# Selective scan of a vision block: scans in place from a constant initial state, with the carry multiplied in by GpSimd

## The diff under test

The decays are written straight into `h`, and the scan runs in place there. From the second tile on the initial state of every scan is the constant 1.0: GpSimd first puts, for eight states in one instruction, the last column of the tile before times the first token's decay (`fade`) into the first column, and ScalarE writes only the columns behind it. ScalarE makes `fade` with two small activations per tile. The product of delta and x is on VectorE in all directions, straight from PSUM, with x loaded in token order. The scalings by B that remain are shared out anew: GpSimd makes 3 in a tile of direction 0 and 4 in each other direction, ScalarE 36, 38, 36 and 36 (before: 37, 40, 37 and 37; GpSimd 8 in direction 1 alone), and the rest come from diagonals on TensorE, now in direction 1 too.

```diff
-    shared = lambda k: k == 1
-    on_pool = lambda k, n, j: shared(k) and n % SHARE == SHARE - 1 and j == SUBS_ACT - 1
-    second_diagonal = lambda k, n: not shared(k) and n % GROUP != 0 and n != 6
-    scaled_subs = lambda k, n: SUBS_ACT - 1 if second_diagonal(k, n) else SUBS_ACT
+    CARRIED = D_STATE // 2
+    CARRY_AT = {5: 0, 0: 1}
+    WHOLE = {0: (0, 1, 4, 6, 8, 12, 15), 1: (0, 1, 2, 4, 6, 8, 10, 12, 14, 15),
+             2: (0, 3, 4, 6, 8, 10, 12, 14), 3: (0, 3, 4, 6, 8, 10, 12, 14)}
+    POOLED = {0: (4, 8, 12), 1: (2, 6, 10, 14), 2: (0, 4, 6, 10), 3: (0, 4, 6, 10)}
+    on_pool = lambda k, n, j: n in POOLED[k] and j == SUBS_ACT - 1
+    scaled_subs = lambda k, n: SUBS_ACT if n in WHOLE[k] else SUBS_ACT - 1
...
-        da = m.sb("s_da", [P, NDA, HALVES, T])
+        fade = m.sb("s_fade", [P, HALVES, D_STATE])
...
-            elif stage == "dx":
-                e.wait_ge(S["turnd"], n)
-                e.copy(flat(dx[:, s]), flat(pr[:, :, :])).then_inc(S["dx"], 1)
+            elif stage == "fade" and tile.t:
+                e.wait_ge(S["delta"], n)
+                if n >= 2:
+                    e.wait_ge(S["carry"], 2 * (n - 1))
+                for half in range(HALVES):
+                    last = e.activation(fade[:, half, :], wts[k]["a_neg"][:, half, :], ACT.Exp,
+                                        scale=delta[:, s, half, first_token(k):first_token(k) + 1])
+                last.then_inc(S["fade"], 1)
...
-                e.tensor_tensor(e1(s), delta[:, s], xc[:, s], ALU.mult).then_inc(S["doubled"], 1)
...
         PLAN_BACK = {
             "PE": {2: "dts", 9: "turnd"},
-            "ACT": {3: "exp", 4: "log", 10: "dx"},
-            "DVE": {5: "delta"},
-            "POOL": {3: "double"},
+            "ACT": {3: "exp", 5: "log", 7: "fade"},
+            "DVE": {6: "delta", 10: "dx"},
         }
...
-                        if i >= NDA:
-                            scanned(e, i - NDA, HALVES - 1)
+                        if g >= 1 and n % CARRIED == 0:
+                            e.wait_ge(S["carry"], 2 * (g - 1) + n // CARRIED + 1)
                         for half in range(HALVES):
-                            last = e.activation(da[:, i % NDA, half, :], delta[:, g % 2, half, :], ACT.Exp,
+                            last = e.activation(h[:, n, half, later(g)], delta[:, g % 2, half, later(g)], ACT.Exp,
                                                 scale=wts[k]["a_neg"][:, half, n:n + 1])
...
-                        if g >= 1:
-                            multiplied(e, i - D_STATE)
+                        if g and n % CARRIED == 0:
+                            e.wait_ge(S["carry"], 2 * (g - 1) + n // CARRIED + 1)
...
-                            first = h[:, n, half, last_token:last_token + 1] if g else 0.0
-                            last = e.tensor_tensor_scan(h[:, n, half, flow], da[:, i % NDA, half, flow], db[:, i % NDB, half, flow],
-                                                        first, ALU.mult, ALU.add)
+                            last = e.tensor_tensor_scan(h[:, n, half, flow], h[:, n, half, flow], db[:, i % NDB, half, flow],
+                                                        1.0 if g else 0.0, ALU.mult, ALU.add)
...
+                    def carry(g, part):
+
+                        if not 1 <= g < TILES:
+                            return
+                        states = slice(part * CARRIED, (part + 1) * CARRIED)
+                        if part == 0:
+                            e.wait_ge(S["fade"], g)
+                        e.wait_ge(S["h"], HALVES * ((g - 1) * D_STATE + (part + 1) * CARRIED))
+                        multiplied(e, (g - 1) * D_STATE + (part + 1) * CARRIED - 1)
+                        e.tensor_tensor(h[:, states, :, first_token(k)], h[:, states, :, last_token],
+                                        fade[:, :, states].rearrange("p a n -> p n a"), ALU.mult).then_inc(S["carry"], 1)
...
+                        g, pair = divmod(p, D_STATE // TOGETHER)
+                        if pair in CARRY_AT:
+                            carry(g if CARRY_AT[pair] else g + 1, CARRY_AT[pair])
                         product(p)
```

More of the change, by code:

```diff
@@ L865, in scans_phase @@
     CGROUPS = D_STATE // GROUP
-    NDA, NDXB, NDB = 3, 3, 2
+    NDXB, NDB = 3, 2
     TOGETHER, GROUPS_KEPT = 2, 3
@@ L871, in scans_phase @@
     SKIP = {2: 0, 3: 1}
-    ADDED = {1: (5, 9), 2: (8, 11), 3: (8, 11)}
-    SKIPPED = 2
-    SHARE = 2
+    ADDED = {1: (5, 9), 2: (7, 11), 3: (7, 11)}
+    SKIPPED = 1
+    CARRIED = D_STATE // 2
+    DIAGONALS = 2
+    CARRY_AT = {5: 0, 0: 1}
     CSLOTS = 3
@@ L878, in scans_phase @@
     turned_in = lambda k: k == 1
-    shared = lambda k: k == 1
-    on_pool = lambda k, n, j: shared(k) and n % SHARE == SHARE - 1 and j == SUBS_ACT - 1
-    second_diagonal = lambda k, n: not shared(k) and n % GROUP != 0 and n != 6
-    scaled_subs = lambda k, n: SUBS_ACT - 1 if second_diagonal(k, n) else SUBS_ACT
-    diagonals = lambda k: 1 if shared(k) else 2
+    WHOLE = {0: (0, 1, 4, 6, 8, 12, 15), 1: (0, 1, 2, 4, 6, 8, 10, 12, 14, 15),
[3 more added lines that the diff above has]
+    scaled_subs = lambda k, n: SUBS_ACT if n in WHOLE[k] else SUBS_ACT - 1
+    pooled_to = lambda k, i: i // D_STATE * len(POOLED[k]) + sum(n < i % D_STATE for n in POOLED[k])
     c_rows, dt_rows, b_rows, b_tokens = kept_rows
-    Tile = namedtuple("Tile", "d t s n own turns lines lows doubled")
+    Tile = namedtuple("Tile", "d t s n own turns lines lows")
     with ExitStack() as stack:
@@ L925, in scans_phase @@
                           "xst0 xst1 xld0 xld1 lowld btl0 btl1 bkeep "
-                          "turned xc proj low turnb btok dts exped log delta doubled turnd dx "
+                          "turned xc proj low turnb btok dts exped log delta fade carry turnd dx "
                           "scaled scaled_pool db da zero zeroed bstore bl0 bl1 bl2 bl3 h prod summed_first summed skipped added y0 y1")
@@ L960, in store_b @@
         def store_b(e, d, t, s):
-            for i in range(diagonals(d)):
+            for i in range(DIAGONALS):
                 there = b_diag[s, i].rearrange("(j m) -> j m", m=D_STATE * P + 1)[:, 0:D_STATE * P]
@@ L969, in store_b, with load_b @@
                 e.dma_start(there, rows, allow_slow_non_contiguous=True).then_inc(S["bstore"], DMA)
-        def load_b(e, d, s, q):
+        def load_b(e, s, q):
             states = slice(q * GROUP, (q + 1) * GROUP)
@@ L974, in load_b @@
             e.dma_start(bdiag[:, states, :], there[0][:, states, :]).then_inc(S[f"bl{q}"], DMA)
-            if diagonals(d) == 2:
-                states = slice(q * GROUP + 1, (q + 1) * GROUP)
-                e.dma_start(bdiag2[:, q], there[1][:, states, :]).then_inc(S[f"bl{q}"], DMA)
+            states = slice(q * GROUP + 1, (q + 1) * GROUP)
+            e.dma_start(bdiag2[:, q], there[1][:, states, :]).then_inc(S[f"bl{q}"], DMA)
         def c_slot(k, j):
@@ L1032, in prepare_pe @@
                 e.wait_ge(S["delta"], n)
[L1033 to L1037, removed]
                 for j in range(SUBS):
@@ L1040, in prepare_pe, with first_token @@
                         at = (j % 2) * D_INNER + half * P
-                        last = e.transpose(pr[:, j // 2, at:at + P], source[:, half, j * P:(j + 1) * P], const["eye"][:, :])
+                        last = e.transpose(pr[:, j // 2, at:at + P], delta[:, s, half, j * P:(j + 1) * P], const["eye"][:, :])
                 last.then_inc(S["turnd"], 1)
+        def first_token(k):
+            return T - 1 if backwards(k) else 0
         def consumed(e, k, n):
@@ L1047, in consumed @@
                 e.wait_ge(S["scaled"], (n - 1) * D_STATE)
-                if shared(k):
-                    e.wait_ge(S["scaled_pool"], (n - 1) * D_STATE // SHARE)
+                e.wait_ge(S["scaled_pool"], pooled_to(k, (n - 1) * D_STATE))
         def prepare_act(e, k, tile, stage):
@@ L1062, in prepare_act @@
                     e.wait_ge(S["cstore"], 3 * DMA * (n - 1))
-                    e.wait_ge(S["bstore"], diagonals(k) * DMA * (n - 1))
+                    e.wait_ge(S["bstore"], DIAGONALS * DMA * (n - 1))
                 e.activation(low[:, :], pr[0:ROWS_ALL, 0, :], ACT.Identity, bias=const["one_row"][:, 0:1]).then_inc(S["low"], 1)
@@ L1098, in prepare_dve @@
                 e.tensor_tensor(flat(dx[:, s]), flat(pr[:, :, :]), flat(xt[:, s]), ALU.mult).then_inc(S["dx"], 1)
[L1100 to L1104, removed]
-                e.tensor_tensor(e1(s), delta[:, s], xc[:, s], ALU.mult).then_inc(S["doubled"], 1)
         PLAN_KEPT = {
             "PE": {-2: "proj0", 0: "proj1", 3: "turnb", 5: "dts", 11: "turnd"},
-            "ACT": {1: "low", 6: "exp", 7: "log", 12: "dx"},
-            "DVE": {4: "btok", 8: "delta"},
-            "POOL": {4: "double"},
+            "ACT": {1: "low", 6: "exp", 7: "log", 9: "fade"},
+            "DVE": {4: "btok", 8: "delta", 12: "dx"},
         }
@@ L1114, in scans_phase @@
```

(71 more changed lines are left out.)

## The computation

```python
def selective_scan(xs, dts, As, Bs, Cs, Ds, dt_bias):
    delta = softplus(dts + dt_bias)
    def step(h, inp):                      # one token
        d_t, x_t, B_t, C_t = inp
        dA = exp(d_t[..., None] * As)                         # d x n
        h = dA * h + (d_t * x_t)[..., None] * B_t[:, :, None, :]
        y = einsum('bkdn,bkn->bkd', h, C_t)
        return h, y
    h0 = zeros(...)
    _, ys = scan(step, h0, ...)
    return ys + Ds * xs
# k = 0: row order, 1: column order, 2 and 3: the same two from the end
```

## Where the time went without the edit

| | before |
|---|---|
| time, median of 3 (lowest, highest) | 24356.48 us (24351.15, 24356.62) |
| profiled execution, span | 24349.2 us |
| busy share of the span: TensorE, VectorE, ScalarE, GpSimd | 96%, 96%, 93%, 85% |
| scans in 1000 us (32 to a tile) in direction 0, 1, 2 | 824, 802, 806 |
| VectorE, GpSimd, ScalarE busy in that 1000 us of direction 0 | 1000.0, 992.6, 998.9 us |
| VectorE, GpSimd, ScalarE busy in that 1000 us of direction 1 | 1000.0, 998.8, 1000.0 us |
| delta times x on GpSimd (L1105), mean of one | 2383 ns |
| copy of delta times x on ScalarE (L1076), mean of one | 998 ns |
| copy of 128x256 on GpSimd (L546), mean of one | 402 ns |
| time of DMA packets, as a share of 16 engines' span | 55% |

### One profiled run, no edit

The page is one execution under the profiler, slowest core; times in us unless marked ns, Lnnn a source line. Parts: engine busy times, 40 slices in busy tenths (PEclk is TensorE's granted clock), DMA queues, the critical chain, the costliest instruction groups (busy, mean ns, idle before and its releaser), DMA issues. The chain is left out here.

```text
span 24349.2 us, 520057 instructions
## 1 busy us (share of the span) xinstructions
PE 23475.9 (96%) x197068; PEld 21113.9 (87%) x197068; DVE 23408.4 (96%) x23358; ACT 22739.3 (93%) x45975; POOL 20766.4 (85%) x6924
## 2 busy tenths in 40 slices
PE   5997989999999999999999999999999999999999
PEld 2775469999999999999999899999999999999987
DVE  7998889999999999999999999999999999999996
ACT  4996579999999999999999999999999999999986
POOL 3000049999999999999999999999999999999997
PEclk8998999999999999999999999999999999999999
DMA  5222555555555555555555566666655666666665
GB/s 191 59 64 96 185 184 188 188 186 189 188 186 188 182 189 188 188 190 189 188 188 188 189 193 195 196 194 195 196 194 190 192 199 193 193 198 194 193 200 189
DMA packets 3815249, 4429.59 MB, mean 182 GB/s; under 512 B 2085381, under 2 KB 3140521, under 8 KB 3532585
## 3 DMA queue, kind: packets, MB, share of 16 engines
q1 hardware_dynamic: 3812776, 4396.31, 55.2%
HBM read 3782.68 MB, written 617.09 MB: 181 GB/s over the span
## 5 line engine op out<-in xcount | busy, mean ns | idle before, releaser
L1475 DVE TENSOR_TENSOR_SCAN s_h<-s_da,s_h,s_db 128x512 f32<-128x512 f32 x16256 | 19189.5, 1273 | 86.9 <-PE s_db L1376 86.1
L1493 POOL TENSOR_TENSOR s_prod<-s_h,s_cb 128x2048 f32<-128x2048 f32 x4096 | 18660.9, 4572 | 357.9 <-DVE s_h L1475 289.6
L1445 ACT ACTIVATE s_da<-s_delta,a_neg 128x512 f32<-128x512 f32 x16384 | 10910.5, 718 | 27.0 <-DVE s_h L1475 0.8
L1434 ACT ACTIVATE s_dxb<-s_dx,s_btok 128x256 f32<-128x256 f32 x19328 | 8592.8, 505 | 30.7 <-PEq L63 30.7
L1389 PE MATMUL s_py<-eye,s_prod 128*128 128x128 f32 x65536 | 8498.0, 273 | 15.4 <-POOL s_prod L1493 15.4
L1376 PE MATMUL s_db<-s_bdiag,s_dx 128*128 128x128 f32 x49664 | 8226.6, 275 | 0.0
L1372 PE MATMUL s_db<-eye,s_dxb 128*128 128x128 f32 x40704 | 7232.2, 275 | 309.5 <-ACT s_dxb L1434 299.9
L1389 PEld LDWEIGHTS s_py<-eye,s_prod 128*128 128x128 f32 x65536 | 7435.7, 141 | 19.4 <-POOL s_prod L1493 19.2
L1376 PEld LDWEIGHTS s_db<-s_bdiag,s_dx 128*128 128x128 f32 x49664 | 6839.4, 191 | 0.0
L1372 PEld LDWEIGHTS s_db<-eye,s_dxb 128*128 128x128 f32 x40704 | 4926.4, 141 | 1380.1 <-issue 698.3
L546 POOL COPY a_spread<-a_rden 128x256 f32<-128x256 f32 x256 | 102.8, 402 | 1645.7 <-DVE a_rden L508 1645.7
(11 more groups left out here) (141 smaller groups left out, 16291.9 us busy)
## 6 DMA issues: line engine op xcount, KB each, us to landing
s_cb<-c_rows SPq DMA_DIRECT2D x2048, 1024.0 KB, 5.8
s_bdiag<-b_diag SPq DMA_DIRECT2D x2048, 256.0 KB, 4.9
s_bdiag<-b_diag SPq DMA_DIRECT2D x1536, 192.0 KB, 6.3
y<-s_yt SPq DMA_DIRECT2D x1024, 256.0 KB, 2.7
s_xc<-xc_own SPq DMA_DIRECT2D x384, 512.0 KB, 9.4
s_yb<-y SPq DMA_DIRECT2D x768, 256.0 KB, 4.0
xc_tok<-c_ot SPq DMA_DIRECT2D x32, 2048.0 KB, 7.6
s_xt<-xc_tok SPq DMA_DIRECT2D x256, 256.0 KB, 5.2
```

Of the source, the lines that this page charges most:

```text
L1434: last = e.activation(dxb[:, i % NDXB, j, :], dx[:, g % 2, j, :], ACT.Copy, scale=btok[:, g % 2, 0, j, n:n + 1])
L1445: last = e.activation(da[:, i % NDA, half, :], delta[:, g % 2, half, :], ACT.Exp, scale=wts[k]["a_neg"][:, half, n:n + 1])
L1475: last = e.tensor_tensor_scan(h[:, n, half, flow], da[:, i % NDA, half, flow], db[:, i % NDB, half, flow], first, ALU.mult, ALU.add)
L1493: e.tensor_tensor(prod[:, p % GROUPS_KEPT], h[:, states], columns.unsqueeze(2).to_broadcast([P, TOGETHER, HALVES, T]), ALU.mult).then_inc( ...
```

## Measured

Run time went down by 1.6%.

| | before | after |
|---|---|---|
| time, median of 4 | 24354.56 us | 23962.08 us (23957.62 to 23967.84) |
| ratio, 95% interval | | 0.984 (0.9828 to 0.9852) |
| profiled execution, span | 24349.2 us | 23966.1 us |
| scans in 1000 us, direction 0, 1, 2 | 824, 802, 806 | 834, 802, 833 |
| a tile, 32 scans, direction 0, 1, 2 | 38.8, 39.9, 39.7 us | 38.4, 39.9, 38.4 us |

The kernel is 392 us faster. By tiles: 0.47 us less in direction 0, nothing in direction 1, 1.29 us less in directions 2 and 3 (a window in direction 3 shows the same 806 and 833 scans). That makes (0.47 + 0 + 2 x 1.29) x 128 = 390 us, so the whole gain is in the scans, and five sixths of it in the two backward directions.

What follows compares the result with a forecast made beforehand. VectorE, GpSimd and ScalarE were taken to bound a scan tile; savings of 0.45, 0.5 and twice 0.8 us in directions 0 to 3, times 128 tiles, give about 325 us less: 24,040 us, between 23,800 and 24,310.

Steps and rivals of the forecast that it cites:

- The scan from a constant is 0.057 us shorter: VectorE's scans: 1.118 us each from a constant against 1.175 us later, 1.8 us less per tile.
- the 1.8 us per tile pay for the 1.2 us of delta times x on VectorE: VectorE: shorter scans save 1.8 us, delta times x adds 1.2 to 1.3 us in directions 0, 2 and 3.
- Direction 0, 38.4 us by GpSimd: Direction 0's tile: GpSimd's eight products, three scalings and two carries make 38.4 us, 0.45 us less.
- Direction 1, 39.4 us by ScalarE: Direction 1's tile: ScalarE, full before, drops scalings and adds 0.5 us of fade; 39.4 us, 0.5 us less.
- the list of bounds, "GpSimd, ScalarE, GpSimd": Fullest engine per tile: GpSimd 38.4 us in direction 0, ScalarE 39.4 in 1, GpSimd 38.9 in 2 and 3.
- Directions 2 and 3, 38.9 us by GpSimd: Tiles of directions 2 and 3: GpSimd with four scalings takes 38.9 us, 0.8 us less in each.
- A scaling was counted with its mean duration, 0.49 us, and a carry at 0.3 us: GpSimd's added work per tile: scalings of 0.49 us and two carries, each an estimated 0.3 us.
- The products were as expected: GpSimd's eight products per tile: about 36.3 us at 4.54 us apiece.
- The way to a slower kernel, a carry that waits for its own product and stalls ScalarE: GpSimd's carries cost 1.0 us instead of 0.3, kernel about 24,680 us; chance of slower 0.13.

## Afterwards

### Why the prediction was right in sum, and where its steps were wrong

The prediction took VectorE, GpSimd and ScalarE for the engines that bound a tile, expected 325 us less, and got 392. The direction and the size of the sum held. Its bounds of three of the four directions did not: 0.5 us per tile too much gain in direction 1 (64 us in all) and 0.5 us too little in each of directions 2 and 3 (about 125 us) partly cancelled, and that the sum came as near as it did is luck.

**Main cause.** The new sharing of the scalings in directions 0, 2 and 3, on top of shorter scans, brings the gain. It takes the second diagonal matmuls of 2 or 3 states per tile off TensorE (0.44 and 0.65 us), which the prediction's sum leaves out, and one scaling off ScalarE (0.40 us), and that paid because the constant initial state had made room on VectorE. With the old sharing put back in these three directions, and all else as changed, the kernel took 24271.25 us instead of 23962.08: 309 of the 392 us were gone, although GpSimd was relieved by it. In directions 2 and 3 TensorE is the engine that could not have kept up: with the old sharing its records alone (the count of each kind times the median distance from its start to the next) are an estimated 38.7 us of a tile, against the 38.4 us that the changed kernel takes, while ScalarE was busy for 37.9 us. How much of the 309 us belongs to each of the two was not measured. With the initial state read from a tile again, and the new sharing kept, it took 24491.38 us, 137 us longer than before the change. With the constant alone in the old kernel it took 24326.26 us, 28 us less. So neither half alone brings the gain: the shorter scans leave the tile to the engines beside VectorE, and the new sharing leaves it to VectorE when the scans stay long.

**The scan from a constant is 0.057 us shorter: right.** The prediction took it from the first tiles. Scans with a constant have a median of 1195 ns, in place or not. Those that read the initial state from memory have 1255 ns in the kernel before,

```profile
L1475 DVE TENSOR_TENSOR_SCAN s_h<-s_da,s_h,s_db x16256: 1242/1255/1392, 3392.4 to 23661.3; 128x512 f32<-128x512 f32 x199
```

(minimum, median, maximum), and 1251 ns in place with the 1.0 taken from a tile of ones. That the 1.8 us per tile pay for the 1.2 us of delta times x on VectorE also held: VectorE went from 1000 busy us in 1000 to 993 in direction 0.

**Direction 0, 38.4 us by GpSimd: right in size, not in its reason.** It measured 38.4 us. The bound was to be GpSimd, but GpSimd was busy for 990 of 1000 us and not full. Two states' diagonals less are 0.44 us of TensorE, close to what the tile gained (0.47), and with the old sharing back it took 39.0 us. ScalarE has a scaling more then, too (0.40 us), so whether TensorE or ScalarE set the 0.47 us is not shown.

**Direction 1, 39.4 us by ScalarE: wrong.** It stayed at 39.9 us. The step that failed is the list of bounds, "GpSimd, ScalarE, GpSimd": the diagonals that the change puts into direction 1 are a term for TensorE that was never summed. Six states with a second diagonal are 12 records of 0.11 us, 1.3 us more per tile, and the engine runs back to back, 1000 us busy in 1000 where it had been 984. ScalarE's own load came out near the forecast: 992 us busy in 1000, 39.6 us of a tile. But with its scalings shortened by 69 us in 1000 the tile stayed at 39.9 us (23968.88 us for the kernel); with TensorE's additions shortened as well it took 38.7 us (23819.24 us; one time each).

**Directions 2 and 3, 38.9 us by GpSimd: wrong by 0.5 us, the other way.** They took 38.4 us. GpSimd is full there, 1000 us busy in 1000, so it is a bound together with TensorE; but its terms were taken too large. A scaling was counted with its mean duration, 0.49 us, and a carry at 0.3 us. From start to start they take 0.45 and 0.21 us, as this piece of GpSimd's timeline of the kernel after shows:

```profile
16013.62 0.47 POOL L1500 TENSOR_SCALAR s_dxb<-s_dx,s_btok 128x256 f32<-128x256 f32 x1
...
16014.07 9.09 POOL L1488 TENSOR_TENSOR s_prod<-s_h,s_cb 128x2048 f32<-128x2048 f32 x2
...
16023.12 0.24 POOL L1512 TENSOR_TENSOR s_h<-s_h,s_fade 128x16 f32<-128x16 f32 x1
16023.33 4.58 POOL L1488 TENSOR_TENSOR s_prod<-s_h,s_cb 128x2048 f32<-128x2048 f32 x1
```

Four scalings and two carries are then 2.2 us instead of 2.6. The products were as expected: the two from 16014.07 to the next instruction take 9.05 us, 4.52 us each against 4.54.

**The way to a slower kernel, a carry that waits for its own product and stalls ScalarE: did not happen.** In windows of directions 0, 2 and 3 no wait for the carry shows among the waits. In direction 1 GpSimd waits about 1.2 us per tile, 31.1 us in 1000, for the decay of the first token (`fade`), but it has the time, busy for 965 of 1000 us (busy us, mean ns | idle before):

```profile
L1512 POOL TENSOR_TENSOR s_h<-s_h,s_fade 128x16 f32<-128x16 f32 x51 | 12.6, 248 | 34.7 <-ACT s_fade L1079 31.1
```

**What stays open.** With the old diagonals the kernel is still 82 us faster than before. By tiles that is 0.3 to 0.4 us less in directions 2 and 3 and about 0.15 us more in direction 0. Before the change TensorE stood still in direction 2 for about 0.7 us per tile, waiting for ScalarE's scalings (us in 1000, times, longest):

```profile
PE s_db L1372 <- ACT s_dxb L1434: 17.9, 25, 0.7
```

With the old sharing and the rest of the change, its idle time before the same transposes is 1.2 us in 1000. Moving the logarithm and delta back to their old steps cost only 5 us, and the constant alone did not help these directions, so neither of those two alone explains it. ScalarE's dropped copy (0.9 us of its tile) would fit, but neither it nor GpSimd's dropped product was tried alone. Nor is it settled what held direction 1 before the change, where three engines were full.

### What to carry to other kernels

Where several engines are busy for 97 of 100 us or more, sum every engine's work of one tile, TensorE's too, from start to start of a run and not from mean durations, and do so again for what each moved piece adds elsewhere. Shortening one of several full engines brings idle time there and little else (28 us here); a gain comes when the room is used to unload the next (392 us). When scaled rows are exchanged for diagonal matmuls, count the records of both.

### What the runs showed of the hardware

- A scan of 128x512 f32 that reads its initial state from a 128x1 operand takes 56 to 60 ns more than one with a constant (median 1251 ns with a tile of ones and 1255 with the last column of the tile before, against 1195). Running it in place costs nothing that shows: 1195 ns with the decays in a buffer of their own, 1195 in place.
- From start to start a scan with a constant takes 1.12 us for 512 columns, 2.2 ns each, against 1.1 ns for the VectorE instruction that makes delta (1.14 us for 1024 columns, from 3414.39 to 3415.53 in the timeline of the kernel before). The Trainium skill, page "DVE: opcode table, instruction layouts, handler registers and perf-mode slots", section "6. Datapath and trigger behaviour", says that the scan's program feeds its result back to an earlier stage and runs at half throughput. The trace agrees, with a factor of 2.0 between these two.
- A 128x128 f32 matmul takes two records of 0.11 us on TensorE at the granted clock of 1.00, an f32 transpose of the same shape one. The Trainium skill, page "FP8 and Floating Point Precision", section "TensorE Precision Notes", has true FP32 run in four passes through the array; by that page the 0.22 us are an estimated 0.055 us for one pass over 128 columns, and no run here shows the passes apart. The page "TensorE: Matmul & The Clock Gate" of the Trainium skill, section "Terms", calls the transpose mode 4 times faster for FP32; set against the f32 matmul of its shape, a transpose is here 2 times faster, and the measurement decides.
- A product of 128x16 columns far apart takes GpSimd 0.24 us, less than its 128x256 copy (0.40 us).
